# Two of four token tiles of a layer norm are normalised on GpSimd in place of VectorE

## The chip, the cores and the metric

The kernel runs on the 8 cores of one Trainium2 chip. Each core does the same program on its own 128 tokens; nothing is exchanged between cores. The metric is the device time of one execution, that of the slowest core, in microseconds.

## What is computed

A transformer block with modulation from a condition vector (adaLN), for 2 batches of 512 tokens of width 512:

```python
mod = (silu(c) @ wmod).reshape(2, 6, 1, 512)      # sa, ca, ga, sb, cb, gb
h = layernorm(x) * (1 + ca) + sa
x = x + ga * attention(h, w_qa, w_qb, w_kva, w_kvb, w_o)   # 32 heads, latent keys and queries
h = layernorm(x) * (1 + cb) + sb
x = x + gb * (h @ W.T + bias + lora(h))
```

`layernorm(x)` is `(x - mean) / sqrt(var + 1e-5)` over the width. The change concerns the first `layernorm` alone. (The gates ga and gb are kept away from zero, which plays no part here.)

## The kernel before

A core has one batch's 512 tokens as four tiles of 128 (tile 0 is its own, in `x_own`; tiles 1 to 3 are in `x_rest`), since its 128 queries need the keys of the whole batch. The program is written by engine: five blocks of instructions, one for each engine, whose order is that of the code. All waits are semaphores written out by hand.

**The opening**, some 20 us, in order:

- SP issues the loads in a row, with no waits before the fourth group of query weights: the own tokens, then for each of four chunks of the width two pieces of 128x512 of `wm_a` (weights of scale and shift, L325) and a part of `w_l` (weights of the latents, L328), then the first rope weights (`rope_in`) and query weights. ScalarE's queue issues the condition and the tiles 1 to 3: tile 1 alone (L976), tiles 2 and 3 together (L977).
- VectorE makes silu(c) and four diagonal matrices of it (L722), which TensorE spreads over the partitions with one product (L460). TensorE then keeps itself busy with products of ones (`keep_warm`, L440): 6, then 4 once the first statistics are there, and 4 once `shift_ready` has counted 1. They stand ahead of the first turned tokens in TensorE's program.
- Layer norm goes by pairs of tiles. VectorE takes `bn_stats` and `bn_aggr` of both tiles (L744 to L750, L726), ScalarE the root (L985), VectorE the reciprocal `rs` (L733) and `shift` = -mean * rs (L734, which counts `shift_ready`). ScalarE then normalises the first tile of the pair (L987, after `shift_ready`) and VectorE the second (L736, next in its own program, counting `xn_dve`).
- TensorE waits for both (`xn_act`, `xn_dve`) and turns the eight 128x128 blocks of the pair (`turn_tokens`, L453).
- VectorE sums the modulation: for each of four chunks c two products of a piece of `wm_a` with silu(c), summed along the row (`sum_modulation`, L740; each waits for its piece). The first of these eight sums stands ahead of the second pair's normalising, the other seven behind it.
- ScalarE applies scale and shift to the turned tokens when a chunk's two sums are there (`modulate`, L992) and writes `h_t`; TensorE multiplies each chunk with `w_l` (L481, L473).

GpSimd fills two constants and makes the identity matrix at the start (L1198 to L1201). The next thing in its program is `rope_cast(0)` (L1232), which waits for `rope_in`; rope work for the keys follows.

**Behind the opening** come 32 slots, one a head, in which scores, softmax, turned probabilities and projections of different heads overlap, and a feed-forward part at the end. The change touches none of this.

The pair's normalising on VectorE before (L729 to L736):

```python
def normalise_tokens(pair):
    both = slice(2 * pair, 2 * pair + 2)
    dve.wait_ge(var_ready, pair + 1)
    dve.wait_ge(sd_ready, pair + 1)
    link(v.reciprocal(rs[:, both], sd[:, both]))
    v.scalar_tensor_tensor(shift[:, both], mv[:, both, 0], -1.0, rs[:, both], ALU.mult, ALU.mult).then_inc(shift_ready, 1)
    n = 2 * pair + 1
    v.tensor_scalar(xn[:, n, :], tokens(n), mv[:, n, 0:1], rs[:, n:n + 1], ALU.subtract, ALU.mult).then_inc(xn_dve, 1)
```

Of the kernel before, what the change touches and what calls it, by code (L numbers as in the profile page):

```python
# [54 lines left out]
def build(nc, x, x_others, cond, small, w_lat, wq_pack, rope_pack, wv_pack, wo_pack, w_mod, w_mod_a,  # L55
# [3 lines left out]
    ALU = mybir.AluOpType  # L59
# [4 lines left out]
    with ctx:  # L64
        def sb(name, shape, dt=fp32, where=ctx):
            return where.enter_context(nc.sbuf_tensor(name, shape, dt))

        def sem(name):
            return ctx.enter_context(nc.semaphore(name))
# [16 lines left out]
        mv = sb("mv", [P, KT, 2])  # L86
        sd = sb("sd", [P, KT])
        rs = sb("rs", [P, KT])
# [26 lines left out]
        xn = sb("xn", [P, KT, H], where=first)  # L115
# [62 lines left out]

        dve_step, pool_step = sem("dve_step"), sem("pool_step")

        ones_ready, e_ready, silu_ready, shift_ready, var_ready, sd_ready, xn_act, xn_dve, turned, diag_ready, mod_ready = (
            sem(n) for n in ("ones_ready", "e_ready", "silu_ready", "shift_ready", "var_ready", "sd_ready", "xn_act", "xn_dve",
                             "turned", "diag_ready", "mod_ready"))
        silu_rows, h_ready, k_summed = (sem(n) for n in ("silu_rows", "h_ready", "k_summed"))
        q_lat_done, kv_done, q_squared, k_squared, q_nrm, k_nrm, q_tok_ready, kp_ready, kc_ready = (
# [38 lines left out]
        def tokens(t):  # L224
            return x_own[:, :] if t == 0 else x_rest[:, t - 1, :]
# [137 lines left out]
        def _(pe):  # L363
# [37 lines left out]
            def query(g, half=0):  # L401

                _, heads, cols, bank = query_part(g, half)
                if g > 0:
                    pe.wait_ge(w_hi_ready, 2 * g)
                    pe.wait_ge(w_lo_ready, 2 * g)
                else:
                    pe.wait_ge(first_hi, 2 * half + 1)
                    pe.wait_ge(first_lo, 2 * half + 1)
                pe.wait_ge(rope_hi_ready, g + 1)  # L410
                pe.wait_ge(rope_lo_ready, 2 * (g + 1))
                if g == 0:
                    pe.wait_ge(qlat_hi, 2)
                    pe.wait_ge(qlat_lo, 2)
                else:

                    pe.wait_ge(q_lo_ready, queries_by(g - 1) if g > 1 else 1)
                hi_a = wh[:, g % W_RING, 0, heads].rearrange("p h d -> p (h d)")
                lo_a = wl[:, g % W_RING, heads].rearrange("p h d -> p (h d)")
                hi_lo_b = wh[:, g % W_RING, 1, heads].rearrange("p h d -> p (h d)")  # L420
                mm(bank[:, cols], qa_lo[:, :], hi_a, start=True, stop=False)
                mm(bank[:, cols], qa_hi[:, :], lo_a, start=False, stop=False)
                mm(bank[:, cols], qa_hi[:, :], hi_a, start=False, stop=False)
                if g == 0:
                    pe.wait_ge(first_hi, 2 * half + 2)
                    pe.wait_ge(first_lo, 2 * half + 2)
                mm(bank[:, cols], qb_lo[:, :], hi_lo_b, start=False, stop=False)
                mm(bank[:, cols], qb_hi[:, :], hi_lo_b, start=False, stop=True).then_inc(q_done, 1)

            def turn_query(g, half=0):  # L430
                count, heads, _, bank = query_part(g, half)
                pe.wait_ge(q_roped, count)
                for h in range(heads.start, heads.stop):
                    last = turn(bank[:, h * P:(h + 1) * P], qs[:, h, :], ident[:, :])
                last.then_inc(qt_done, 1)
# [13 lines left out]
            def turn_tokens(pair):  # L449

                for n, (c, k) in enumerate((c, k) for c in range(HC) for k in range(2)):
                    token = 2 * pair + k
                    last = turn(turned_part(pair, c)[:, k * P:(k + 1) * P], xn[:, token, c * P:(c + 1) * P], ident[:, :])  # L453
                    if n % 4 == 3:
                        last.then_inc(turned, 1)
# [9 lines left out]
            keep_warm(KEEP_WARM_EARLY)  # L465
            for pair in range(2):
                pe.wait_ge(xn_act, pair + 1)
                pe.wait_ge(xn_dve, pair + 1)
                turn_tokens(pair)

            def key_latents(c, n):
# [222 lines left out]
        def _(dve):  # L694
            v = nc.vector
            chain = [0]

            def link(ins):

                chain[0] += 1  # L700
                ins.then_inc(dve_step, 1)
                dve.wait_ge(dve_step, chain[0])
# [26 lines left out]
# [3 lines that stand above are left out]
                dve.wait_ge(sd_ready, pair + 1)  # L732
                link(v.reciprocal(rs[:, both], sd[:, both]))  # L733
                v.scalar_tensor_tensor(shift[:, both], mv[:, both, 0], -1.0, rs[:, both], ALU.mult, ALU.mult).then_inc(shift_ready, 1)  # L734
                n = 2 * pair + 1
                v.tensor_scalar(xn[:, n, :], tokens(n), mv[:, n, 0:1], rs[:, n:n + 1], ALU.subtract, ALU.mult).then_inc(xn_dve, 1)  # L736

            def sum_modulation(c, place):
                dve.wait_ge(ld_mod[(SCALE_A, SHIFT_A)[place]][c], 16)
# [5 lines left out]
            link(v.bn_stats(stats[:, 1, :], tokens(1)))  # L745
            aggregate(0)
            normalise_tokens(0)
            dve.wait_ge(ld_pair[1], 16)
            v.bn_stats(stats[:, 2, :], tokens(2))
            link(v.bn_stats(stats[:, 3, :], tokens(3)))  # L750
            aggregate(1)
            dve.wait_ge(silu_rows, 1)
            sum_modulation(0, 0)
            normalise_tokens(1)
            sum_modulation(0, 1)
            for c in range(1, HC):
# [38 lines left out]
            def query_low(g, half=0):  # L795
                count, _, cols, bank = query_part(g, half)
                dve.wait_ge(q_hi_ready, count)
                v.tensor_tensor(q_lo[:, g % 2, cols], bank[:, cols], q_hi[:, g % 2, cols].bitcast(fp32),
                                ALU.subtract).then_inc(q_lo_ready, 1)
# [28 lines left out]
            def keys_low(k):  # L828
                _, keys, _ = key_half(k)
                dve.wait_ge(kt_hi_ready, k + 1)  # L830
                v.scalar_tensor_tensor(kt_lo[:, keys], kt_bank[k][:, 0:2 * P], gk_col, kt_hi[:, keys].bitcast(fp32), ALU.mult,
                                       ALU.subtract).then_inc(kt_lo_ready, 1)
# [140 lines left out]
        def _(act):  # L973
# [51 lines left out]
            def scale_keys(k):  # L1025
                tiles, _, lat = key_half(k)
                for t in range(2):
                    last = a.activation(kp[:, 2 * k + t, 0:KVR], lat[:, t, 0:KVR], ACT.Copy, scale=rms[:, 1 + 2 * k + t:2 + 2 * k + t])
                last.then_inc(kp_ready, 1)
# [159 lines left out]
        def _(pool):  # L1189
            gp = nc.gpsimd  # L1190
            chain = [0]

            def link(ins):
# [6 lines left out]
            pool.wait_ge(ones_ready, 2)  # L1200
            gp.affine_select(ident[:, :], ones[:, :], pattern=[[-1, P]], compare_op=ALU.is_equal, fill=0.0, base=0,  # L1201
                             channel_multiplier=1).then_inc(ident_ready, 1)
            def rope_low(g):

                pool.wait_ge(rope_hi_ready, g + 1)
                raw = rope_in[:, g % RAW_WQ]
                gp.tensor_tensor(wl[:, g % W_RING, :, KVR:P], raw[:, 0], wh[:, g % W_RING, 0, :, KVR:P].bitcast(fp32),
                                 ALU.subtract).then_inc(rope_lo_ready, 1)

                pool.wait_ge(rope_lo_ready, 2 * g + 1)  # L1210
                gp.tensor_tensor(wh[QRB:P, g % W_RING, 1, :, KVR:P], raw[QRB:P, 1],
                                 wh[QRB:P, g % W_RING, 1, :, KVR:P].bitcast(fp32), ALU.subtract).then_inc(rope_lo_ready, 1)
                pool.wait_ge(rope_lo_ready, 2 * g + 2)
# [19 lines left out]

            rope_cast(0)
            rope_low(0)
            pool.wait_ge(ld_rope, 16)
            rope_keys()
            rope_cast(1)
            rope_low(1)

            pool.wait_ge(kp_ready, 2)
# [18 lines left out]
            for i in slots():  # L1260
                g, r = divmod(i, GH)
                n = i - 1
                if n >= 0 and not on_vector(n):
                    pool.wait_ge(rec_ready, n + 1)
                    gp.tensor_tensor(probs[:, n % PROBS, :], probs[:, n % PROBS, :],  # L1265
                                     row_rec[:, n % PROBS:n % PROBS + 1].broadcast_to((P, S)),
                                     ALU.mult).then_inc(normed, 1)
                if i + 1 in (2, 3):
                    rope_low(i + 1)
                if i >= WO_LAG:  # L1270
                    wo_low(i - WO_LAG)
                if i - 1 in ABSORBED_IN:
                    rope_low(ABSORBED_IN[i - 1])
                if i in LOW_AT:
                    wo_low_last(LOW_AT.index(i))
# [90 lines left out]
```

## Time and profile before

| | |
|---|---|
| median of 3 runs | 151.01 us |
| the runs | 151.52, 151.01, 150.68 us |
| profiled execution, span of the slowest core | 149.1 us |
| spans of the eight cores | 147.7 to 149.1 us |
| busy, slowest core | TensorE 135.2, weight load 114.0, VectorE 121.4, ScalarE 100.1, GpSimd 89.8 us |
| moved by DMA | 27.28 MB, mean 183 GB/s |

The span runs from the first to the last instruction of a core. The profiled execution is known by its span; the time of a run holds what lies around it as well, which makes 1.9 us between 149.1 and the median. Busy shares are averages over the whole span. In rows, a line such as L736 is that of the kernel before; `[idle before <-releaser]` at the end of a row is the time for which the engine sat idle ahead of it, and what ended that. PE is TensorE, PEld its weight load, DVE VectorE, ACT ScalarE, POOL GpSimd, SP the queue of loads.

### The profile page before, as it was taken

Reading aid. Unit: us, or ns where it says so; the run is one execution under the profiler, and the core shown is the slowest. Engines: PE = TensorE matmul, PEld = TensorE weight load, DVE = VectorE, ACT = ScalarE, POOL = GpSimd, SP = SyncE. Lnnn points to the kernel's source line nnn. Section 1 sums busy time; section 2 is a strip of 40 time slices with the busy share of each in tenths; the row PEclk is TensorE's granted clock in tenths of the full one; section 3 lists DMA queues with packets and bytes.
Section 4 is the critical chain, followed back from the end, with each engine's and each line's share of the span. In section 5 each row is a group of like instructions: output and inputs, shape, how many; then the busy total and the mean of one; then the engine's idle time right before and its main releaser. Section 6 shows DMA issues by size and latency. Waiting matters only on the chain.

```text
span 149.1 us, 2615 instructions; the slowest of 8 cores (147.7 to 149.1 us)
## 1 busy us (share of the span) xinstructions
PE 135.2 (91%) x833; PEld 114.0 (76%) x833; DVE 121.4 (81%) x268; ACT 100.1 (67%) x230; POOL 89.8 (60%) x94
## 2 busy tenths in 40 slices
PE   0499988999988998999999999999999979999993
PEld 0298877888776676888788877888878858879993
DVE  0489757958999999999997998999999887777612
ACT  3425586977976598696867759786899587751300
POOL 1000079556856687666658756667798899993300
PEclk9999999999999999999999999999999999999999
DMA  4999997498999981474779207935993910000002
GB/s 107 205 288 322 332 339 243 149 228 274 275 313 323 320 296 41 97 253 43 232 202 338 112 8 144 347 134 169 257 348 101 353 49 0 0 2 0 0 4 70
DMA packets 10526, 27.28 MB, mean 183 GB/s; under 512 B 1552, under 2 KB 2320, under 8 KB 9360
## 3 DMA queue, kind: packets, MB, share of 16 engines
q1 hardware_dynamic: 10080, 26.32, 57.8%
q10 hardware_dynamic: 432, 0.79, 2.3%
q8 instruction: 7, 0.11, 0.3%
q14 instruction: 7, 0.06, 0.1%
HBM read 26.84 MB, written 0.26 MB: 182 GB/s over the span
## 4 chain that ended last, share of the span: by engine, by line
PE 38%; DVE 31%; ACT 11%; issue 8%; DMA 7%; SPq 4%; ACTq 0%; DVEq 0%
DMA wm_a<-in_w_mod_a 7%; DVE neg_max L904 6%; PE ps L551 5%; DVE mod_sum L717 4%; DVE pt_lo L883 3%; PE ps L537 3%; PE ps L581 3%; SPq L325 3%; PE ps L687 2%; PE ps L583 2%; PE ps L582 2%; ACT pt_hi L1121 2%; ACT probs L1141 2%; PE ps L521 2%; PE ps L565 2%
## 5 line engine op out<-in xcount | busy, mean ns | idle before, releaser
L1251 POOL TENSOR_TENSOR wo_lo<-wo_in,wo_hi 128x512 fp32r<-128x512 f32 x28 | 37.2, 1332 | 7.6 <-ACT wo_hi L1096 7.6
L1265 POOL TENSOR_TENSOR probs<-probs,row_rec 128x512 f32<-128x512 f32 x25 | 26.5, 1059 | 19.2 <-DVE row_rec L874 18.9
L1141 ACT ACTIVATE probs<-ps,neg_max 128x512 f32<-128x512 f32 x32 | 22.1, 690 | 12.5 <-DVE neg_max L904 12.5
L883 DVE TENSOR_TENSOR pt_lo<-ps,pt_hi 128x512 fp32r<-128x512 f32 x32 | 21.9, 684 | 2.5 <-ACT pt_hi L1121 2.2
L904 DVE TENSOR_REDUCE neg_max<-ps 128x1 f32<-128x512 f32 x32 | 21.6, 676 | 2.5 <-PE ps L527 2.5
L1121 ACT ACTIVATE pt_hi<-ps 128x512 fp32r<-128x512 f32 x32 | 19.2, 599 | 5.9 <-PE ps L537 5.6
L537 PEld LDWEIGHTS ps<-ident,probs 128*128 128x128 f32 x128 | 15.9, 140 | 4.3
L537 PE MATMUL ps<-ident,probs 128*128 128x128 f32 x128 | 19.1, 272 | 0.0
L1096 ACT ACTIVATE wo_hi<-wo_in 128x512 fp32r<-128x512 f32 x28 | 17.8, 634 | 0.2 <-DMA wo_in<-in_wo_pack 0.2
L581 PE MATMUL ps<-wo_hi,v_lo 128*128 128x512 f32 x28 | 12.3, 438 | 2.3 <-issue 1.3
L521 PE MATMUL ps<-kt_hi,q_hi 128*128 128x512 f32 x32 | 14.2, 445 | 0.1
L717 DVE SCALAR_TENSOR_TENSOR mod_sum<-wm,s_col,mod_sum 128x512 f32<-128x512 f32 x12 | 12.6, 1051 | 0.3
L524 PE MATMUL ps<-kt_hi,q_lo 128*128 128x512 f32 x32 | 12.7, 398 | 0.0
L527 PE MATMUL ps<-kt_lo,q_hi 128*128 128x512 f32 x32 | 12.6, 393 | 0.0
L1232 POOL CAST wh<-rope_in 128x512 fp32r<-128x512 f32 x2 | 1.2, 610 | 18.0 <-DMA rope_in<-in_rope_pack 18.0
L583 PE MATMUL ps<-wo_hi,v_hi 128*128 128x512 f32 x28 | 11.1, 395 | 0.0
L582 PE MATMUL ps<-wo_lo,v_hi 128*128 128x512 f32 x28 | 11.0, 393 | 0.0
L551 PE MATMUL ps<-pt_lo,kc 128*128 128x512 f32 x32 | 9.3, 414 | 0.6 <-DVE pt_lo L883 0.6
L551 PE MATMUL ps<-pt_hi,kc 128*128 128x512 f32 x32 | 8.9, 399 | 0.0
L565 PE MATMUL ps<-x_sb,wv_in 128*128 128x128 f32 x64 | 8.5, 276 | 0.0
L383 PEld LDWEIGHTS ps<-wq_in 128*128 128x128 f32 x64 | 8.1, 191 | 0.4
L383 PE MATMUL ps<-wq_in 128*128 128x64 f32 x64 | 8.2, 269 | 0.0
(170 smaller groups left out, 323.5 us busy)
## 6 DMA issues: line engine op xcount, KB each, us to landing
wo_in<-in_wo_pack SPq DMA_DIRECT2D x7, 1024.0 KB, 8.1
wq_in<-in_wq_pack SPq DMA_DIRECT2D x8, 512.0 KB, 10.8
wm<-in_w_mod SPq DMA_DIRECT2D x16, 256.0 KB, 6.7
wm_a<-in_w_mod_a SPq DMA_DIRECT2D x8, 256.0 KB, 10.1
rope_in<-in_rope_pack SPq DMA_DIRECT2D x8, 256.0 KB, 9.9
wv_in<-in_wv_pack SPq DMA_DIRECT2D x8, 256.0 KB, 4.2
wo_last<-in_wo_pack SPq DMA_DIRECT2D x1, 1024.0 KB, 8.0
w_ffn_sb<-in_w_ffn SPq DMA_DIRECT2D x1, 1024.0 KB, 10.9
```

The costliest lines, as they stand in the source:

```text
L521: mm(bank[:, :], q_hi[:, g % 2, cols], kt_hi[:, :], start=True, stop=False)
L537: last = turn(t_bank[i % 2][:, j * P:(j + 1) * P], probs[:, i % PROBS, j * P:(j + 1) * P], ident[:, :])
L551: last = mm(pv_bank[:, :], kc[:, j, :], part[:, g % 2, j].rearrange("p h q -> p (h q)"), start=(part is pt_hi and j == 0), stop=(part is p ...
L581: mm(o_bank[:, :], lo[:, cols], w_hi, start=(m == 0), stop=False)
L717: return v.scalar_tensor_tensor(total, rows, s_col[:, k:k + 1], total, ALU.mult, ALU.add)
L883: v.tensor_tensor(pt_lo[:, g % 2, :, h, :], t_bank[i % 2][:, :].rearrange("p (j q) -> p j q", q=P), pt_hi[:, g % 2, :, h, :].bitcast(fp32) ...
L904: v.reduce_max(neg_max[:, i % PROBS:i % PROBS + 1], s_bank[i % 2][:, :], AX_X, negate=True).then_inc(max_ready, 1)
L1096: a.activation(wo_hi[:, m % WO_RING, :], wo_in[:, m // GH % 2, m % GH, :], ACT.Copy).then_inc(wo_hi_ready, 1)
L1121: a.activation(pt_hi[:, g % 2, :, h, :], t_bank[i % 2][:, :].rearrange("p (j q) -> p j q", q=P), ACT.Copy).then_inc(t_hi_ready, 1)
L1141: a.activation(probs[:, i % PROBS, :], s_bank[i % 2][:, :], ACT.Exp, bias=neg_max[:, i % PROBS:i % PROBS + 1], accum_out=row_sum[:, i % PR ...
L1251: gp.tensor_tensor(wo_lo[:, m % WO_RING, :], wo_in[:, m // GH % 2, m % GH, :], wo_hi[:, m % WO_RING, :].bitcast(fp32), ALU.subtract).then_ ...
L1265: gp.tensor_tensor(probs[:, n % PROBS, :], probs[:, n % PROBS, :], row_rec[:, n % PROBS:n % PROBS + 1].broadcast_to((P, S)), ALU.mult).the ...
```

## The change

VectorE no longer normalises the second tile of each pair; GpSimd does, behind its setup and ahead of its rope work, when `shift_ready` has counted the pair. The semaphore that TensorE waits for is counted by GpSimd and has a new name.

```diff
@@ tensor block
             for pair in range(2):
                 pe.wait_ge(xn_act, pair + 1)
-                pe.wait_ge(xn_dve, pair + 1)
+                pe.wait_ge(xn_pool, pair + 1)
                 turn_tokens(pair)
@@ vector block, normalise_tokens
                 v.scalar_tensor_tensor(shift[:, both], mv[:, both, 0], -1.0, rs[:, both], ALU.mult, ALU.mult).then_inc(shift_ready, 1)
-                n = 2 * pair + 1
-                v.tensor_scalar(xn[:, n, :], tokens(n), mv[:, n, 0:1], rs[:, n:n + 1], ALU.subtract, ALU.mult).then_inc(xn_dve, 1)
@@ gpsimd block
             gp.affine_select(ident[:, :], ones[:, :], pattern=[[-1, P]], compare_op=ALU.is_equal, fill=0.0, base=0,
                              channel_multiplier=1).then_inc(ident_ready, 1)
+            for n in (1, 3):
+                pool.wait_ge(shift_ready, n // 2 + 1)
+                gp.tensor_scalar(xn[:, n, :], tokens(n), mv[:, n, 0:1], rs[:, n:n + 1], ALU.subtract,
+                                 ALU.mult).then_inc(xn_pool, 1)
```

## Rows read from the trace of the kernel before

**Rows 1.** The list of cores: span and mean granted clock of TensorE.
```profile
core 0: 148.6 us, clock 1.000
core 1: 147.8 us, clock 0.999
core 2: 148.6 us, clock 1.000
...
core 4: 149.1 us, clock 1.000
```

**Rows 2.** Chain of waits, core 4, first 32 us: start, length, what.
```profile
6.91 10.30 DMA wm_a<-in_w_mod_a
...
18.71 0.47 ACT h_t L992
```

**Rows 3.** Stretches, core 4: length, five engines' busy time, clock, DMA share, GB/s.
```profile
13.40:17.20 3.80, 3.77 (x29) 3.60 (x30) 2.77 (x10) 2.95 (x6) 0.00 (x0) 1.00 1.03 329
```

**Rows 4.** Timeline of VectorE, core 4, 7 to 20 us: start, length, instruction.
```profile
9.52 0.54 DVE L736 TENSOR_SCALAR xn<-x_rest,mv,rs 128x512 f32<-128x512 f32 x1
10.10 0.69 DVE L749 BATCH_NORM_STATS2 stats<-x_rest 128x6 f32<-128x512 f32 x1
...
12.44 0.54 DVE L736 TENSOR_SCALAR xn<-x_rest,mv,rs 128x512 f32<-128x512 f32 x1
12.90 0.68 DVE L740 CUSTOM_DVE_ANT_0 wm_a<-wm_a,ps 128x512 f32<-128x512 f32 x1
...
17.23 0.69 DVE L740 CUSTOM_DVE_ANT_0 wm_a<-wm_a,ps 128x512 f32<-128x512 f32 x1 [1.04 <-DMA wm_a<-in_w_mod_a]
...
17.92 0.69 DVE L740 CUSTOM_DVE_ANT_0 wm_a<-wm_a,ps 128x512 f32<-128x512 f32 x1
```

**Rows 5.** Waits of the first 21 us, core 4: total us, times, longest.
```profile
POOL wh L1232 <- DMA rope_in<-in_rope_pack: 18.0, 1, 18.0
...
PEld ps L481 <- DMA w_l<-in_w_lat: 1.0, 1, 1.0
```

**Rows 6.** Groups of GpSimd by form, core 4: count, busy us, mean ns, idle before.
```profile
L1251 POOL TENSOR_TENSOR wo_lo<-wo_in,wo_hi 128x512 fp32r<-128x512 f32 x28 | 37.2, 1332 | 7.6 <-ACT wo_hi L1096 7.6
L1265 POOL TENSOR_TENSOR probs<-probs,row_rec 128x512 f32<-128x512 f32 x25 | 26.5, 1059 | 19.2 <-DVE row_rec L874 18.9
...
L1232 POOL CAST wh<-rope_in 128x512 fp32r<-128x512 f32 x2 | 1.2, 610 | 18.0 <-DMA rope_in<-in_rope_pack 18.0
```

**Rows 7.** Timeline of GpSimd, core 4, behind its setup.
```profile
19.42 0.61 POOL L1232 CAST wh<-rope_in 128x512 fp32r<-128x512 f32 x1 [18.01 <-DMA rope_in<-in_rope_pack]
20.11 0.73 POOL L1207 TENSOR_TENSOR wl<-rope_in,wh 128x256 fp32r<-128x256 f32 x1
```

**Rows 8.** Timeline of ScalarE, core 4: the tiles that it normalises.
```profile
9.64 0.81 ACT L987 ACTIVATE xn<-x_own,shift,rs 128x512 f32<-128x512 f32 x1 [0.50 <-DVE shift L734]
...
12.56 0.81 ACT L987 ACTIVATE xn<-x_rest,shift,rs 128x512 f32<-128x512 f32 x1 [0.56 <-DVE shift L734]
```

**Rows 9.** Timeline of TensorE, core 4: both pairs turned, last latent chunk.
```profile
12.06 1.04 PE L453 MATMUL ps<-ident,xn 128*128 128x128 f32 x8
13.43 1.09 PE L453 MATMUL ps<-ident,xn 128*128 128x128 f32 x8 [0.32 <-ACT xn L987]
...
19.31 0.56 PE L481 MATMUL ps<-w_l,h_t 128*128 128x192 f32 x2 [0.86 <-ACT h_t L992]
```

**Rows 10.** Timeline of TensorE, core 2: last latent chunk.
```profile
18.88 0.56 PE L481 MATMUL ps<-w_l,h_t 128*128 128x192 f32 x2
```

**Rows 11.** Timeline of TensorE, core 0: second pair turned.
```profile
13.71 1.09 PE L453 MATMUL ps<-ident,xn 128*128 128x128 f32 x8 [1.06 <-ACT xn L987]
```

**Rows 12.** Timeline of VectorE, core 1: token statistics, the last two sums.
```profile
10.32 0.69 DVE L749 BATCH_NORM_STATS2 stats<-x_rest 128x6 f32<-128x512 f32 x1 [1.50 <-DMA x_rest<-in_x_others]
...
16.16 0.68 DVE L740 CUSTOM_DVE_ANT_0 wm_a<-wm_a,ps 128x512 f32<-128x512 f32 x1
...
16.77 0.68 DVE L740 CUSTOM_DVE_ANT_0 wm_a<-wm_a,ps 128x512 f32<-128x512 f32 x1
```

More of the change, by code:

```diff
@@ L179, in build @@
         dve_step, pool_step = sem("dve_step"), sem("pool_step")
-        ones_ready, e_ready, silu_ready, shift_ready, var_ready, sd_ready, xn_act, xn_dve, turned, diag_ready, mod_ready = (
-            sem(n) for n in ("ones_ready", "e_ready", "silu_ready", "shift_ready", "var_ready", "sd_ready", "xn_act", "xn_dve",
+        ones_ready, e_ready, silu_ready, shift_ready, var_ready, sd_ready, xn_act, xn_pool, turned, diag_ready, mod_ready = (
+            sem(n) for n in ("ones_ready", "e_ready", "silu_ready", "shift_ready", "var_ready", "sd_ready", "xn_act", "xn_pool",
                              "turned", "diag_ready", "mod_ready"))
```

## The prediction

> **What bounds the kernel now.** I read the list of cores first, since the slowest core is the time. Core 4 is the slowest with a span of 149.1 us; cores 0 and 2 are 0.5 us and core 1 is 1.3 us shorter, and the mean granted clock is 0.999 or 1.000 on each [rows 1]. The change touches only the first 20 us, so the view to read next is the chain of waits of the opening. On core 4 it holds one piece of 10.30 us that is a transfer: a chunk of `wm_a` (the weights of scale and shift), issued at 6.91 us and on the chip at 17.2. Only then come the last VectorE sums, and at 18.71 ScalarE's last pass over h [rows 2]. No engine's arithmetic stands on the chain before 17.2 us.
>
> The table by stretches says why: the sixteen DMA engines are busy all the time (their share is 1.03 from 13.4 to 17.2 us, at 329 GB/s) [rows 3]. Nothing that is computed releases these transfers: they were issued in a row at the start and behind no wait. When they land is therefore a floor that the change doesn't move.
>
> VectorE's own timeline shows both instructions that the change takes away: 0.54 us at 9.52 and 0.54 us at 12.44. The reader is to see what becomes of VectorE afterwards: it comes to the chunk at 17.23 after 1.04 us of idleness that a DMA ended, and starts the very last sum at 17.92, 0.69 us later [rows 4]. In the stretch without waits these sums follow each other every 0.61 us (16.16 to 16.77 on core 1 [rows 12]), so the last one too was held for about 0.08 us. The waits of the opening name two more floors of the same kind: TensorE's weight load of the last latent chunk sat idle for 1.0 us for `w_l`, and GpSimd's first rope cast waited 18.0 us for `rope_in` [rows 5].
>
> **What is removed from VectorE.** Two instructions. Behind the second, the next sum starts 0.46 us after it (12.44 to 12.90); behind the first, `bn_stats` starts 0.58 us after it (9.52 to 10.10) [rows 4]. So VectorE can be earlier by 0.46 us for certain, and by 1.04 us at most, if the third and fourth token tile had already landed on core 4 at 9.5 us; on core 1 they had not, and `bn_stats` waited 1.50 us for them [rows 12]. On core 4 all of it goes into the wait at 17.23, which grows from 1.04 to 1.5 or 2.1 us. What is late next is the same transfer. **Gain: 0.**
>
> **What is added to GpSimd.** Two tensor_scalars of 128x512 and two waits on `shift_ready`, no DMA. Behind them in GpSimd's program stands the rope cast, which starts at 19.42 us [rows 7]; from the end of its setup GpSimd has nothing to do, so all that is moved ahead of the cast is hidden if it ends by then. GpSimd issues no DMA and SP's queue waits for nothing here, so no queue is shifted.
>
> The start comes from ScalarE, which waits for the same semaphore and starts its own half of each pair at 9.64 and 12.56 us, ending the second at 13.37 (12.56 + 0.81) [rows 8]. The instruction's length on GpSimd isn't in this trace. Bounds from the nearest rows: a one-input cast of 128x512 takes 0.61 us; the two-input products and differences of the same shape take 1.06 and 1.33 us [rows 6]. Below 0.61 would gain nothing, as ScalarE's 0.81 us half is then the later one in any case. I take 0.61 us, since a tensor_scalar streams one tile in and one out like the cast, and its other two operands are one number for each partition. The upper end is 1.33.
>
> - First pair: 9.64 + 0.61 = 10.25 us, at most 10.97. TensorE starts turning this pair at 12.06, as its warm-up products stand ahead of them in its program [rows 9]. Hidden, with over 1 us to spare even at 1.33.
> - Second pair: 12.56 + 0.61 = 13.17, before ScalarE's 13.37, so TensorE starts at 13.43 as before [rows 9]. At 1.33 it would be 13.89, and TensorE would start at 13.95, **0.52 us late**. What covers that on core 4 is TensorE's idleness of 0.86 us before the last latent chunk at 19.31 [rows 9]. If that cover is gone, each further microsecond costs one. Core 2 shows no idle time at all before that chunk [rows 10], so I give it no cover: it would lose 0.52 and come to 148.6 + 0.52 = 149.1 us, level with core 4. So even the upper end costs 0.
>
> A longer pause of TensorE could lower its clock. At 1.33 us core 4's pause of 0.32 before the second pair grows to 0.84; core 0 already pauses 1.06 us there [rows 11], and its mean granted clock is 1.000 [rows 1]. Cost 0.
>
> **The sum.** 149.1 us of span + 0 - 0 = 149.1. The profiled execution is known by its span alone; the median of the runs is 151.01, so 1.9 us lie outside the span, and nothing of the change is there. Forecast: 151.0 us, no change. A measurement of this kernel tells about 0.5%, or 0.75 us, from no change; the runs of before lie between 150.68 and 151.52.
>
> **Rival 1, slower: GpSimd is slow on this form, and its wait takes the place of ScalarE's.** If it works through the tile once for each of its two operations, each at the 1.33 us of rows 6, it takes 2.66 us. The second pair ends at 12.56 + 2.66 = 15.22 and TensorE starts at 15.28, 1.85 us late. Less the cover, that is 0.99 us on core 4 (150.1) and, with none, 1.85 on core 2 (148.6 + 1.85 = 150.45), so the span grows by 1.35: **152.4 us**. It decides from 0.81 + 0.5 = 1.31 us per instruction on core 2 (ScalarE's length and the distance to core 4), and is seen in the time from some 2.1. Against it: the longest mean of this shape in rows 6 is 1.33, and that has two wide inputs where this form has one. For it: no row shows the form itself. Chance 0.08.
>
> **Rival 2, slower at the first call.** An operation that GpSimd has not run before might cost extra the first time. The first tile has 12.06 - 0.06 - 10.25 = 1.75 us to spare; beyond that TensorE's first pair is late, and after another 0.32 and 0.86 us (its pause and its cover) the end is. The trace speaks against it: the first rope cast takes 0.61 us like the mean of its two, and the first two-input difference starts 0.08 us behind it and takes 0.73 [rows 6, 7]. By these rows the extra is 0 and the time 151.0. Any extra of over 1.75 + 0.32 + 0.86 = 2.9 us would show in full. Chance 0.02.
>
> The Trainium skill, "GPSIMD Engine Reference", section 2.1 (Instruction dispatch), states that the first call to freshly loaded code pays a load of about 6 us that no instruction of the profile shows. By that rule, as an estimate from that page, the end would be 6 - 2.9 = 3.1 us late: 154.1 us. The trace doesn't agree for the operations it has, as the 0.61 and 0.73 us above show.
>
> **Rival 3, faster: VectorE is the bound after all.** In runs where the weights land earlier than in the profiled one, VectorE's time would be on the path. Core 1 shows such an opening: its sums run until 16.77 without a DMA wait [rows 12]. Then 0.46 us come out: **150.6 us**, still within the half percent. Against it: on core 4 TensorE, which needs ScalarE's half at 13.37 either way, has only its idle 0.86 us [rows 9] to give; on core 2 it has none [rows 10]. Chance 0.12. With the token tiles early too, 1.04 us: 150.0, chance 0.04.
>
> **How the numbers follow.** Forecast (151.0) 0.74; rival 3 0.12 and 0.04; rival 1 0.08; rival 2 0.02. Faster by over 0.5% is only the full 1.04 us: 0.04, and 0.01 for scatter: 0.05. Slower by over 0.5%: 0.08 + 0.02 + 0.01 = 0.11. Within: 0.84. The range takes in rival 3's 150.6 and the scatter of the runs shown, from 150.4 to 151.6; left out are 152.4, 150.0 and the first-call case, 0.14 together.
>
> **What would show it.** Right: two GpSimd rows of about 0.6 us at 9.6 and 12.6 us; VectorE's sums earlier by 0.46 us or more in the middle of the opening; its DMA wait before the seventh sum longer by as much; the last sums, the last h pass and the rope cast at the same time as before. The first step would be wrong if GpSimd's row took over 1.31 us and TensorE's second turning waited for it until the last chunk moved. The floor would be wrong if the last `wm_a` chunk came sooner, or if the last h pass came earlier than 18.7 us on the slowest core although its weights did not. The whole is wrong if the time moves by over 0.75 us.

## The result and the profile after

The changed kernel takes 152.82 us (median of 4 runs, 152.60 to 153.04), beside 151.19 us for the kernel before (median of 4 runs, the three shown above among them): a ratio of 1.0109, with a 95% interval of 1.0079 to 1.0139. The forecast was no change, 151.0 us. (In some executions further down, of the kernel before too, cores stayed at a lower clock to the end; all times are from the others, and the two profiles of the early-turning kernel, in which there are such cores, are read on cores that did not.)

The list of cores after answers to [rows 1]:

```profile
core 2: 149.9 us, clock 1.000
...
core 4: 149.3 us, clock 1.000
...
core 6: 148.6 us, clock 1.000
core 7: 151.1 us, clock 0.989
```

Two things stand there. The cores at full clock lie at 148.6 to 150.0 us, about 1 us above those of before (147.7 to 149.1). And the slowest core is 1.1 us above all of them and the only one whose mean clock isn't 1.000.

The first comes from a row of GpSimd that the trace of before could not show. In the page, the group of the new line (count, busy us, mean ns of one, idle before):

```profile
L1203 POOL TENSOR_SCALAR xn<-x_rest,mv,rs 128x512 f32<-128x512 f32 x2 | 4.2, 2079 | 9.4 <-DVE shift L734 9.4
```

One instruction takes **2.08 us**; 0.61 was forecast, and 1.33 was the upper bound [rows 6]. On core 7, GpSimd's and TensorE's timelines show what it holds up (start, length, instruction; the first is GpSimd's):

```profile
9.72 2.08 POOL L1203 TENSOR_SCALAR xn<-x_rest,mv,rs 128x512 f32<-128x512 f32 x1 [8.33 <-DVE shift L734]
12.90 2.07 POOL L1203 TENSOR_SCALAR xn<-x_rest,mv,rs 128x512 f32<-128x512 f32 x1 [1.09 <-DVE shift L734]
19.35 0.61 POOL L1235 CAST wh<-rope_in 128x512 fp32r<-128x512 f32 x1 [4.37 <-DMA rope_in<-in_rope_pack]
```

```profile
11.95 1.06 PE L453 MATMUL ps<-ident,xn 128*128 128x128 f32 x8
15.12 1.07 PE L453 MATMUL ps<-ident,xn 128*128 128x128 f32 x8 [2.10 <-POOL xn L1203]
16.02 0.49 PE L481 MATMUL ps<-w_l,h_t 128*128 128x192 f32 x2
16.35 1.78 PE L473 MATMUL ps<-w_l,h_t 128*128 128x128 f32 x8
17.93 0.85 PE L481 MATMUL ps<-w_l,h_t 128*128 128x192 f32 x2
18.57 1.69 PE L473 MATMUL ps<-w_l,h_t 128*128 128x128 f32 x8
...
21.32 0.49 PE L481 MATMUL ps<-w_l,h_t 128*128 128x192 f32 x2
```

The first tile is done at 11.80, ahead of TensorE's first pair at 11.95. The second ends at 14.97, 1.3 us behind ScalarE's half, which started at 12.84 and takes 0.81. TensorE's wait, which ended on ScalarE before [rows 9], now ends on GpSimd after 2.10 us of pause. From there to the last latent chunk at 21.32 TensorE waits for nothing: the cover (pauses behind the second pair that a late start can use up) is gone, and the last chunk starts 2.0 us later than on core 4 in [rows 9]. The rope cast starts at 19.35 us, as before [rows 7].

The second thing is the length of those products: 1.78 and 1.69 us where the same eight take 1.05 on core 2. The stretches of core 7 say why (length, busy time of the five engines, granted clock, DMA share, GB/s):

```profile
13.00:15.00 2.00, 0.02 (x1) 0.00 (x0) 1.56 (x5) 1.10 (x2) 1.98 (x1) 1.00 0.99 256
15.00:16.00 1.00, 0.88 (x8) 0.91 (x9) 0.43 (x3) 0.21 (x1) 0.00 (x0) 1.00 1.05 342
16.00:17.00 1.00, 1.00 (x8) 1.00 (x7) 1.00 (x3) 1.00 (x3) 0.00 (x0) 0.74 1.08 375
17.00:18.00 1.00, 1.00 (x7) 1.00 (x6) 0.60 (x3) 1.00 (x3) 0.00 (x0) 0.50 0.97 347
...
19.00:20.00 1.00, 1.00 (x7) 1.00 (x7) 0.00 (x0) 0.98 (x3) 0.61 (x1) 0.55 1.15 335
```

TensorE does nothing from 13.0 to 15.1 us. It starts again at its full clock, 2.4 GHz, and falls to half, 1.2 GHz, between 16 and 17 us, although it is busy by then. From 20 us on it has its full clock again. Core 2, whose pause was 1.32 us, keeps its clock; its second pair and last latent chunk:

```profile
14.57 1.07 PE L453 MATMUL ps<-ident,xn 128*128 128x128 f32 x8 [1.32 <-POOL xn L1203]
...
19.12 0.49 PE L481 MATMUL ps<-w_l,h_t 128*128 128x192 f32 x2
```

From the second pair to that chunk it needs 4.55 us, core 7 needs 6.20, which is 1.65 more. Without them, as an estimate, core 7 would end at some 149.5 us and core 3, at 150.0, would be the slowest, so 1.1 us of the fall are in the time. In three of the four executions the slowest core was at 0.989; in the fourth, 152.60 us, two others were at 0.982 and the slowest was not.

VectorE is earlier, as forecast. On core 4 the sum behind the second shift starts at 12.50, right after it, and VectorE then waits for weights again (its timeline; second and seventh sum):

```profile
12.50 0.68 DVE L738 CUSTOM_DVE_ANT_0 wm_a<-wm_a,ps 128x512 f32<-128x512 f32 x1
...
15.84 0.69 DVE L738 CUSTOM_DVE_ANT_0 wm_a<-wm_a,ps 128x512 f32<-128x512 f32 x1 [0.22 <-DMA wm_a<-in_w_mod_a]
```

Nothing comes of it: on this core the weights landed early, and TensorE's late second pair sets the end all the same, with its last latent chunk at 19.46.

### The profile page after: what moved, and what is told of

The parts are those of the page before. It is cut to its first block, busy times and chain, and to the rows that moved or that the text cites. A ratio compares the mean times of both kernels' runs of the same rounds, so it can differ in the third digit from the quotient of the medians.

```text
span 151.1 us, 2615 instructions; the slowest of 8 cores (148.6 to 151.1 us)
## 1 busy us (share of the span) xinstructions
PE 136.0 (90%) x833; PEld 115.1 (76%) x833; DVE 120.2 (80%) x266; ACT 99.9 (66%) x230; POOL 94.0 (62%) x96
## 4 chain that ended last, share of the span: by engine, by line
PE 43%; DVE 30%; ACT 10%; issue 7%; DMA 6%; POOL 1%; ACTq 1%; DVEq 0%
DVE neg_max L902 6%; DMA x_rest<-in_x_others 6%; PE ps L551 5%; DVE mod_sum L717 4%; PE ps L473 3%; DVE pt_lo L881 3%; PE ps L537 3%; PE ps L581 3%; PE ps L687 2%; PE ps L383 2%; PE ps L583 2%; PE ps L582 2%; ACT probs L1139 2%; ACT pt_hi L1119 2%; PE ps L521 2%
## 5 line engine op out<-in xcount | busy, mean ns | idle before, releaser
L1203 POOL TENSOR_SCALAR xn<-x_rest,mv,rs 128x512 f32<-128x512 f32 x2 | 4.2, 2079 | 9.4 <-DVE shift L734 9.4
```

## The experiments

The theory after the first look, A: the change costs twice. GpSimd's tile is 1.27 us later than ScalarE's, and TensorE starts late by that, less its cover. And the longer pause is followed, on some core, by a fall of the clock, and that core is then the slowest. Rivals: only the wait counts and the fall is chance (B); GpSimd's work beside VectorE costs by itself (C); VectorE's freed time is worth something (D); the loss comes from VectorE's sums running earlier or from the new order (E). Letters further down are named where they come up.

**Products in the pause.** The changed kernel, and behind the first pair four products of ones, which keep TensorE busy:

```diff
                 turn_tokens(pair)
+                if pair == 0:
+                    keep_warm(4)
```

> The changed kernel, with four more products of ones on TensorE between the first and the second turned pair, in the pause of 1.0 to 2.1 us that it spends waiting for GpSimd's second tile. Theory A (two costs: a wait of 2.08 - 0.81 = 1.27 us for GpSimd, and behind the longer pause a fall of the granted clock on some core, which then is the slowest): the second turned pair still starts when GpSimd ends, but no core shows a clock of 0.989, the spans lie at 149 to 150.2, and the time is 151.6 to 152.1. Theory B (only the wait counts; the clock of one core would have fallen anyway): the clock still falls on some core and the time stays at 152.8. If the products reach past GpSimd's end, up to 0.3 us is lost on cores with a short pause.

151.64 us, ratio 1.0056 (1.0036 to 1.0076). A core at 0.989 in 1 of 10 executions, and that one took 152.9 us. The second pair still starts only when GpSimd is done (on the slowest core, core 6, GpSimd ends at 15.85 us and the pair starts at 15.99, with 1.69 us of pause left); so about half of the loss went with the falls alone. B is out.

**One tile at a time.** The other tile stays on VectorE, with a semaphore of its own (its lines are left out here; the second experiment has `(3,)`).

```diff
-            for n in (1, 3):
+            for n in (1,):
```

> Only the second tile goes to GpSimd; the fourth stays on VectorE. Theory A: GpSimd's 2.08 us end at about 11.9 us, ahead of TensorE's first turned pair at 12.1 to 12.4, so nothing waits and the time is that of the kernel before, 151.2, within 0.3. Rival C (GpSimd's work beside VectorE costs by itself, through the token statistics that run at the same time): the token statistics take over 0.69 us each, or the time is 151.7 or more. Rival D (VectorE's freed 0.5 us is worth something): 150.7 or less.

> Only the fourth tile goes to GpSimd; the second stays on VectorE. Theory A: the whole loss is here, 152.8, with the second turned pair at some 14.9 us and a clock of 0.989 on some core. Rival: half of the loss comes from the first tile, then 152.0 or less.

The second tile alone: ratio 1.0026 (1.0002 to 1.0049), a fall in 1 of 10. The statistics beside GpSimd's work take 0.69 and 0.68 us as before, and on core 4 GpSimd's 2.08 us end at 12.21, ahead of the first pair at 12.36. C and D are out. The 0.3% is at the edge of what can be told, and it isn't a wait for GpSimd; it comes up again below. The fourth tile alone: 152.48 us, ratio 1.0110 (1.0078 to 1.0143), a core at 0.989 in each of 4 executions. It carries the whole loss. Its slowest core, TensorE:

```profile
14.65 1.06 PE L453 MATMUL ps<-ident,xn 128*128 128x128 f32 x8 [2.29 <-POOL xn L1206]
15.55 0.76 PE L481 MATMUL ps<-w_l,h_t 128*128 128x192 f32 x2
16.11 1.92 PE L473 MATMUL ps<-w_l,h_t 128*128 128x128 f32 x8
```

**The wait without the move.** The kernel before; GpSimd normalises both tiles a second time, into the gates' tile, and TensorE waits for that too.

```diff
                 pe.wait_ge(xn_dve, pair + 1)
+                pe.wait_ge(xn_pool, pair + 1)
...
+            for n in (1, 3):
+                pool.wait_ge(shift_ready, n // 2 + 1)
+                gp.tensor_scalar(gates[:, n // 2, :], tokens(n), mv[:, n, 0:1], rs[:, n:n + 1], ALU.subtract,
+                                 ALU.mult).then_inc(xn_pool, 1)
```

> The kernel before, in which VectorE normalises the second and fourth tile as it did; GpSimd computes the same two tiles once more into a tile that is unused at that time (the gates' tile), and TensorE waits for it as well. Theory A (TensorE's wait for GpSimd is the cost): the loss is that of the change, 152.6 to 153.0. Rival E (the loss comes from VectorE's sums running earlier, or from another order of the engines): 151.2.

153.07 us, ratio 1.0126 (1.0105 to 1.0147), a fall in each of 4 executions. VectorE does all that it did before and the loss is as large, so a wait of TensorE is enough for it. E is out as the main cause, but not as a part: GpSimd's instruction is 0.23 us longer here than in the change, so that the equal loss is in part luck (see the small rest below). On its slowest core VectorE's tile and GpSimd's stand beside each other:

```profile
13.11 0.54 DVE L737 TENSOR_SCALAR xn<-x_rest,mv,rs 128x512 f32<-128x512 f32 x1
```

```profile
13.29 2.31 POOL L1206 TENSOR_SCALAR gates<-x_rest,mv,rs 128x512 f32<-128x512 f32 x1 [2.44 <-DVE shift L735]
```

**What the form costs by itself.** The kernel before, with GpSimd instructions behind its setup on a tile unused then (one execution):

```diff
+            a, b, one, two = gates[:, 0, :], gates[:, 1, :], ones[:, 0:1], ones[:, 1:2]
+            link(gp.memset(gates[:, :, :], 1.0))
+            link(gp.tensor_scalar(b, a, one, two, ALU.subtract, ALU.mult))
+            link(gp.tensor_scalar(b, a, 1.0, 2.0, ALU.subtract, ALU.mult))
+            link(gp.tensor_scalar(b, a, one, None, ALU.mult))
+            link(gp.tensor_scalar(b, a, 2.0, None, ALU.mult))
+            link(gp.tensor_scalar(b[:, 0:P], a[:, 0:P], one, two, ALU.subtract, ALU.mult))
+            link(gp.tensor_tensor(b, a, one.broadcast_to((P, H)), ALU.mult))
```

> The kernel before, with seven more instructions on GpSimd right behind its setup, one after the other, on a tile that is unused then, at a time when VectorE is nearly idle: a memset of 128x1024, then on 128x512 a tensor_scalar of two operations with two per-partition operands (the form of the change), one with two constants, one of one operation with a per-partition operand, one with a constant, the two-operation form on 128x128, and a product of a tile with a broadcast column. Theory F (the form itself is slow, by operation count): two operations 2.0 to 2.1 us also with VectorE idle, one operation 1.0 to 1.3, constants as dear as columns. Theory G (the per-partition operands are dear): constants 0.6 to 0.8, columns 2.1. Theory H (the 2.08 us came from VectorE's work at the same time): 0.6 to 1.1 here for all. The broadcast product 1.0 to 1.1 in all of them.

The letters here: the form is slow by its number of operations (F), its columns of one number for each partition are dear (G), the length came from VectorE's work at the same time (H). GpSimd's timeline, in the order of the diff, behind the memset:

```profile
2.41 2.08 POOL L1205 TENSOR_SCALAR gates<-gates,ones 128x512 f32<-128x512 f32 x1
4.57 2.02 POOL L1206 TENSOR_SCALAR gates<-gates 128x512 f32<-128x512 f32 x1
6.69 1.57 POOL L1207 TENSOR_SCALAR gates<-gates,ones 128x512 f32<-128x512 f32 x1
8.35 1.49 POOL L1208 TENSOR_SCALAR gates<-gates 128x512 f32<-128x512 f32 x1
9.94 0.87 POOL L1209 TENSOR_SCALAR gates<-gates,ones 128x128 f32<-128x128 f32 x1
10.89 1.04 POOL L1210 TENSOR_TENSOR gates<-gates,ones 128x512 f32<-128x512 f32 x1
```

2.08 us is the form's own price: VectorE's first instruction came at 4.81 us. G and H are out. F holds for two operations and for constants, which are nearly as dear; its figure for one operation (1.0 to 1.3) was too low, at 1.57 and 1.49. A tensor_tensor whose second input is a broadcast column costs half of the two-operation tensor_scalar. The time was 150.42 us, beside a median of 150.80 before: work in GpSimd's idle stretch for which nobody waits is free.

**Shorter instructions.** First, the upper half of the fourth tile on GpSimd and the rest on VectorE, as before. Then both tiles on GpSimd with one product; this kernel leaves out the subtraction of the mean on these tiles. Rival I: handing over to GpSimd costs, whatever its length.

```diff
+                cols = slice(0, H // (1 + pair))
+                v.tensor_scalar(xn[:, n, cols], tokens(n)[:, cols], mv[:, n, 0:1], rs[:, n:n + 1], ALU.subtract, ALU.mult).then_inc(xn_dve, 1)
...
+            pool.wait_ge(shift_ready, 2)
+            gp.tensor_scalar(xn[:, 3, H // 2:], tokens(3)[:, H // 2:], mv[:, 3, 0:1], rs[:, 3:4], ALU.subtract,
+                             ALU.mult).then_inc(xn_pool, 1)
```

> The kernel before, with only the upper half of the columns of the fourth tile on GpSimd, the lower half and the second tile on VectorE. GpSimd's instruction is then some 1.1 us (half of 2.08, a little more for what it costs to start). Theory A (the cost is what GpSimd's end is later than ScalarE's, less TensorE's cover): it ends 0.3 us behind ScalarE's 0.81, TensorE's pause is about 0.6 us, no clock falls, and the time is 150.9 to 151.3. Rival I (the mere handing over to GpSimd costs, whatever its length): 151.6 or more.

```diff
-                gp.tensor_scalar(xn[:, n, :], tokens(n), mv[:, n, 0:1], rs[:, n:n + 1], ALU.subtract,
-                                 ALU.mult).then_inc(xn_pool, 1)
+                gp.tensor_tensor(xn[:, n, :], tokens(n), rs[:, n:n + 1].broadcast_to((P, H)),
+                                 ALU.mult).then_inc(xn_pool, 1)
```

> The changed kernel, with GpSimd's tensor_scalar replaced by one product of the tile with rs, spread along the columns; the subtraction of the mean is left out for tiles 1 and 3. GpSimd's instruction then takes 1.04 us in place of 2.08, within the bounds that the prediction used, with VectorE's two instructions gone as in the change. Theory A (the loss is the length of GpSimd's instruction): the second pair starts about 0.25 us behind ScalarE's end, no clock falls, and the time is 150.6 to 151.2, as the prediction's sum says for its bounds. Rival I (the handing over costs whatever its length): 151.6 or more. Rival D (VectorE's freed time is worth something once GpSimd is quick): below 150.6.

The half tile takes 1.32 us (1.1 was expected): ratio 1.0018 (0.9994 to 1.0042), a fall in 2 of 10, where none was expected. The product takes 1.04: ratio 1.0031 (1.0017 to 1.0045), a fall in none of 8. On core 5 of the second, GpSimd and then TensorE:

```profile
12.99 1.04 POOL L1203 TENSOR_TENSOR xn<-x_rest,rs 128x512 f32<-128x512 f32 x1 [1.84 <-DVE shift L734]
```

```profile
14.18 1.07 PE L453 MATMUL ps<-ident,xn 128*128 128x128 f32 x8 [1.38 <-POOL xn L1203]
```

Both are within the half percent: at 1.32 and 1.04 us, within the bounds that the prediction used, 0.61 to 1.33 us, no more than some 0.3% is lost, and the instruction's length is the main cost (I is out as the main one). No version beat the kernel before.

**The small rest** of 0.2 to 0.3% has a place in the profiles, behind the opening. On every core, take the stretch from TensorE's first product with `qa_lo` (`ps<-wh,qa_lo`) to its first score (`ps<-kt_hi,q_hi`). In the kernel before, the doubled normalising, the forms and the half tile it takes 4.25 to 4.47 us. In the change, the two kernels with filled pauses and the product it takes 4.57 to 4.83, and with one tile moved 4.67 to 4.98. So it is about 0.3 us longer on every core where VectorE's program has lost an instruction, whatever GpSimd takes, and not longer where it has lost none. The time from the first score to the end is the same, 121.6 to 122.1 us. The profile shows where: VectorE, and TensorE waiting for its `qs`, on core 1 before and then on core 1 of the change:

```profile
23.12 0.21 DVE L789 TENSOR_TENSOR q_sin<-ps,ropeq 128x64 f32<-128x64 f32 x1
23.25 0.21 DVE L790 TENSOR_TENSOR q_sin<-ps,ropeq 128x64 f32<-128x64 f32 x1
...
24.17 0.44 PE L434 MATMUL ps<-ident,qs 128*128 128x128 f32 x2 [0.25 <-DVE qs L793]
```

```profile
24.79 0.23 DVE L787 TENSOR_TENSOR q_sin<-ps,ropeq 128x64 f32<-128x64 f32 x1
25.25 0.23 DVE L788 TENSOR_TENSOR q_sin<-ps,ropeq 128x64 f32<-128x64 f32 x1 [0.23 <-issue]
...
26.19 0.44 PE L434 MATMUL ps<-ident,qs 128*128 128x128 f32 x2 [0.61 <-DVE qs L791]
```

VectorE waits there for nothing that the profile shows ("issue"); why it pauses is not shown. Its size fits the 0.3% of the second tile alone, for which nobody waits, and most of the product's 0.3%. The doubled normalising doesn't have it; there GpSimd's instruction, 0.23 us longer, makes up for most of it.

**The pause without the wait.** The kernel before, with `KEEP_WARM_EARLY = 0`: the first pair is turned early, and TensorE pauses although nothing is late. Run twice. Rival J: the clock falls with the late start of the latents' products, not with the pause. Theory A2, here and below, is A with one thing changed: a pause makes a fall possible, but doesn't fix it.

> The kernel before (VectorE normalises), without the eight products of ones that TensorE makes between the statistics and the first turned pair. The first pair is then turned some 1.5 us earlier, at about 10.5 us, and TensorE pauses for about 2 us between the pairs although nothing is late: the second pair is ready at 13.4 us as before. Theory A, its second cost alone (a pause of this kind lowers the granted clock for a while): some cores fall to half the clock behind the pause, their mean is 0.989 or lower, and the time is 151.8 to 152.4. Rival J (the clock fell with the late start of the latents' products, not with the pause): no clock falls and the time is 150.6 to 151.1.

> The same kernel as in the run without the eight products of ones, once more, for a profile on an undisturbed chip. In that run one core paused 2.44 us between its pairs and kept its full clock behind them. Theory A2 (a pause makes a fall possible, but doesn't fix it): in the executions some cores show 0.989 or less, the slowest core is one of them when it does, and where a fall follows the pause between the pairs the clock is at half for some 3 us from 1 to 3 us behind the pause's end; 151.6 to 152.4. Rival J (the pause has no part in it): no fall before 20 us on any core, and 150.6 to 151.1 where no core falls later.

Ratio 1.0072 (1.0035 to 1.0108) and 1.0027 (0.9979 to 1.0075). In each of the five executions that count, 3 to 7 cores show 0.989, where the kernel before beside these two runs shows it in none of 14 (and in 2 of 50 beside the other experiments). In the second profile, core 7, with ScalarE's tile on time (TensorE, then stretches):

```profile
14.04 1.97 PE L453 MATMUL ps<-ident,xn 128*128 128x128 f32 x8 [1.91 <-ACT xn L987]
15.81 0.85 PE L481 MATMUL ps<-w_l,h_t 128*128 128x192 f32 x2
```

```profile
12.20:14.00 1.80, 0.00 (x0) 0.00 (x0) 1.76 (x8) 1.11 (x2) 0.00 (x0) 0.84 1.03 315
14.00:15.00 1.00, 0.95 (x5) 0.96 (x6) 1.00 (x5) 0.57 (x1) 0.00 (x0) 0.50 0.95 325
```

So a pause brings the fall without any lateness; J is out. A pause's length doesn't decide it: in the first of these two profiles core 4 paused 2.44 us and kept its clock until a later pause. What decides is left open. Without lateness it costs less, 0.7 and 0.3%.

**Products later in the pause.** The changed kernel, with the four products between ScalarE's tile and GpSimd's.

```diff
                 pe.wait_ge(xn_act, pair + 1)
+                if pair == 1:
+                    keep_warm(4)
                 pe.wait_ge(xn_pool, pair + 1)
```

> The changed kernel, with four products of ones on TensorE between ScalarE's tile of the second pair and GpSimd's, so that they always fit into the 1.27 us by which GpSimd ends later. Theory A2: the pause falls into two pieces of at most 1 us, no core shows 0.989, and what is left is the wait alone: 151.4 to 151.9, the same as with the products at the other place. Theory B (the clock falls all the same): 152.6 to 153.0.

Inconclusive in time: one execution counts, 153.07 us, with core 1 at 0.989. That core had already paused 1.69 us for ScalarE's tile, so the expectation of two pieces of at most 1 us failed, and with it that no core would fall.

**The change and the filled pause beside each other, once more.**

> The changed kernel itself, once more and beside the next one on one chip, to count how often a core falls to 0.989. Theory A2: in most executions at least one core shows 0.989, the slowest core is one of them, and the time is 152.4 to 153.0. Theory B (the fall is chance of the first chip): 0.989 in few executions, and then 151.4 to 151.9.

> The kernel with four products of ones right behind the first turned pair, once more. Theory A2: 0.989 in at most two executions of ten, and the time is 0.9 to 1.3 us below the changed kernel beside it and 0.6 to 1.0 above the kernel before. Theory B: the same count of falls and the same time as beside it.

The change: 152.82 us, ratio 1.0126 (1.0098 to 1.0155), a fall in 3 of the 5 executions that count: 152.82 to 153.10 us with one, 151.48 and 151.66 without. (A sixth, 153.34 us with four cores at 0.989, is not in the ratio.) The filled pause: 151.72 us, ratio 1.0061 (1.0038 to 1.0084), a fall in 1 of 12. The kernel before beside them: 150.91 us, a fall in 1 of 17. The split: 152.82 - 151.72 = 1.1 us are the clock, and 151.72 - 150.91 = 0.8 us are left without it. Of these some 0.3 us are VectorE's pause behind the opening, as the stretch above takes 4.57 to 4.80 us in the filled pause too; about 0.5 us remain for the wait.

## Why the prediction was wrong

- **VectorE's gain of 0** held: nothing was gained. That its wait for the weights grows was not seen, as in this profile they landed earlier (0.22 us of wait on core 4). What the sum put at nothing without a reason is a cost of taking VectorE's instructions out: 0.3 us, in a stretch behind the opening, which the change was thought not to touch.
- **Rival 3** fell: with GpSimd's instruction at 1.04 us and VectorE's work gone, the ratio was 1.0031.
- **The step that failed is the price of GpSimd's instruction.** "I take 0.61 us, since a tensor_scalar streams one tile in and one out like the cast", with 1.33 as "the upper end". It is 2.08. A bound from other operations of the engine, two-input ones of the same shape, was no bound: the form costs by its operations too (1.57 with one, 2.08 with two; so not a whole pass for each, as rival 1 had it). The Trainium skill, "GPSIMD Engine Reference", section 4.1 (Engine selection), puts one-input work on GpSimd at roughly line rate; this case's trace doesn't agree for tensor_scalar, 2.08 us against VectorE's 0.54 [rows 4].
- **With that number in it, the sum comes near, but by luck.** 12.56 + 2.08 + 0.06 = 14.70, 1.27 us late; on core 2, taken to have no cover, 148.6 + 1.27 = 149.9, or 0.8 us above 149.1, and without the falls 0.8 was measured. But of the 0.8 measured some 0.3 are VectorE's pause. And core 2 had cover: small waits in [rows 10] carry no idle mark, but from its second pair at 13.51 us to the last chunk at 18.88 it took 5.37 us, and where nothing waits 4.55. That is 0.8 us of cover (on core 4 the same reading gives 1.3, not 0.86). With these covers the sum gives 148.6 + 1.27 - 0.8 = 149.1 on core 2 and no loss on core 4. In the profile after, core 2's last chunk came only 0.2 us later (19.12), and its span of 149.9 us holds a wait of 0.88 us for query weights. Core 2 before, and after:

```profile
13.51 1.09 PE L453 MATMUL ps<-ident,xn 128*128 128x128 f32 x8 [0.72 <-ACT xn L987]
...
18.88 0.56 PE L481 MATMUL ps<-w_l,h_t 128*128 128x192 f32 x2
```

```profile
21.61 0.66 PE L383 MATMUL ps<-wq_in 128*128 128x64 f32 x4 [0.88 <-DMA wq_in<-in_wq_pack]
```

One reason for the 0.5 us of wait that were measured is that tiles land later on some core of another execution: in both profiles of the filled pause the slowest core is the one on which GpSimd starts its second tile last (13.78 and 14.04 us; the sum has 12.56).

- **"A longer pause of TensorE could lower its clock ... Cost 0"** failed with it. That was argued at 0.84 us, from a core that paused 1.06; rival 1, at 2.66 us, carried a pause of 2.17 and no price for it. The fall costs 1.1 us, more than the wait.
- **Rival 1** is what happened, at 0.08, and its 152.4 for a 2.66 us instruction is near 152.8 only by luck: the length was too large, core 2's cover was left out, and so were the clock and VectorE's pause. The range left it out. With no row for the form itself, the rival should have had more than 0.08.
- **Rival 2** fell: the first call takes 2.08 us, the second 2.07.

## What to carry to other kernels

When an instruction moves to another engine, a row of another operation on that engine is no bound for its length: look for the form itself, or take several times the nearest row as the far end. A wait on TensorE has two prices, the lateness and what the clock does after the pause, and the second can be the larger; on eight cores it is enough that one of them falls. An idle engine is free only as long as nobody waits for what it makes: the second tile's 2.08 us held nobody up, the fourth tile's set the start of TensorE. And an instruction taken out of an engine's program can cost time further on: compare stretches that the change should not touch, on all cores.

## What the runs showed of the hardware

On GpSimd, on 128x512 of f32: tensor_scalar with two operations 2.08 us, with one 1.57; a product with a broadcast column 1.04; a cast 0.61. Two such products would cost, as an estimate, no more than the one tensor_scalar.

GpSimd's tensor_scalar took 2.31 us where VectorE's tensor_scalar ran at the same time, and 2.08 without; VectorE's kept its 0.54. The output went to another tile as well, but with output to that same tile and no VectorE beside it, it took 2.08. The Trainium skill, "SBUF — State Buffer", section "Who interferes with whom", says that VectorE's tensor_scalar can take a port pair which the two engines share, and that whoever comes second waits; that GpSimd, which started 0.18 us later, lost 0.23 us agrees in kind. The kernel with the forms doesn't: on its core 0 VectorE's tensor_scalar started at 8.29 us and took 0.93, and GpSimd's, which started at 8.33, kept its 1.49.

TensorE's clock can fall to half after it has resumed work: on core 7 of the changed kernel 1 to 2 us behind the pause's end, for about 3 us. On core 7 of the early-turning kernel it fell before the pause had ended.

With one or two instructions less in VectorE's program, the stretch from the first product with `qa_lo` to the first score took 0.3 us or more longer on all 64 cores of eight profiles (4.57 to 4.98 us, 4.25 to 4.47 without), with a pause of VectorE in it for which no wait is shown.
